# Layer four's attention: scores a unit ahead in four banks of their own, transposes in single banks

## The diff under test

The scores of unit n + 1 are issued at the end of step n and have banks 0 to 3 to themselves. The transposes of a unit go to four single banks out of the ring of banks 4 to 7, two of them ahead of a piece of `rest` and two behind it; ScalarE releases each after its own exponential. VectorE's copies of the values (`l3_vv`) and sums into x (`x_add`) come two steps of `rest` behind the products that they read, and hold their banks until then. The rate at which `rest` is advanced goes from 2.1 to 2.3 steps. `l3_scores` of VectorE and GpSimd is called `l3_masked`. The diff is cut to its core:

```diff
@@ -30,7 +30,7 @@
 
 L1_RATE, L1_SLACK = (0.7, 0.85, 0.85, 0.85), 1
 L2_SLACK, L2_SPACE = 2, (238, 18)
-L3_RATE, L3_SLACK = 2.1, 2
+L3_RATE, L3_SLACK = 2.3, 2
 L3_MLP2_SLACK, L3_MLP2_RATES = 12, (8.0, 9.5, 9.5)
 L3_MLP3_SLACK, L3_MLP3_RATE = 4, 2.3
...
@@ -325,8 +325,8 @@
 
         for i in range(2):
             self.pl.emit("x_add", key, i, g=g, src=(kind, src), events=events)
-            if kind == "side":
-                self.pl.free("side", src, i)
+            if kind == "side" or key[0][:2] == "l3":
+                self.pl.free(kind, src, i)
         return ("empty", kind, src, 1)
 
...
@@ -1137,9 +1137,10 @@
                 yield from pl.until(self.side)
                 pl.bank(self.side, "out32", t, h)
                 pl.emit("out32", t, h, w=W[w], over=("pool.l3_ao", n))
-                pl.free("out32", t, h)
                 yield
             pl.free("ao", t, by=("full", "out32", t, 1))
+            yield
+            yield
             self.x_done[g] = self.x_add(t, g, t, self.x_done[g], kind="out32")
             yield
 
...
@@ -1151,14 +1152,18 @@
                 yield from pl.until(self.misc)
                 pl.bank(self.misc, "rows", ("l3v", *t), h)
                 if kind == "a":
-                    pl.emit("l3_values", g, h, hs=("hs", u), hs_done=begun[t]["hs_done"], dst=("vv", t))
+                    pl.emit("l3_values", g, h, hs=("hs", u), hs_done=begun[t]["hs_done"])
                 else:
-                    pl.emit("rows2", ("l3v", *t), h, w="l3_w_kv", off=D, src=("ctx", g), src_done=None, dst_key=("vv", t))
+                    pl.emit("rows2", ("l3v", *t), h, w="l3_w_kv", off=D, src=("ctx", g), src_done=None, dst_key=None)
+                yield
+            for h in range(2):
+                yield
+                pl.emit("l3_vv", t, h)
                 pl.free("rows", ("l3v", *t), h)
-                yield
             if kind == "a":
                 pl.free("hs", u, by=("full", "rows", ("l3v", *t), 1))
             ready[t] = ("empty", "rows", ("l3v", *t), 1)
+            yield
 
         def norm2(g):
 
...
@@ -1187,13 +1192,18 @@
 
         def scores(n):
             kind, g, b = self.units[n]
-            pl.slot(sm, "sm", n)
+            while (kind, g) not in begun:
+                next(rest)
             pl.bank(four, "four", "l3", n, 0)
             pl.emit("l3_scores", n, **begun[kind, g])
-            pl.free("four", "l3", n, 0)
             if b == GB - 1:
                 pl.free("qp", (kind, g), by=("full", "four", "l3", n, 0))
                 pl.free("kT", (kind, g), by=("full", "four", "l3", n, 0))
+
+        def masked(n):
+            pl.slot(sm, "sm", n)
+            pl.emit("l3_masked", n)
+            pl.free("four", "l3", n, 0)
 
         def shifted(n):
             kind, g, b = self.units[n]
...
@@ -1203,12 +1213,15 @@
             if kind == "b" and b == GB - 1:
                 pl.free("mask2", g, by=("dve.l3_shift:b", n))
 
-        def probs(n):
-            pl.slot(pt, "pt", n)
-            pl.bank(four, "four", "l3", n, 1)
-            pl.emit("l3_probs", n)
-            pl.free("four", "l3", n, 1)
-            pl.free("sm", n, by=("full", "four", "l3", n, 1))
+        def probs(n, half):
+            if half == 0:
+                pl.slot(pt, "pt", n)
+            for r in (2 * half, 2 * half + 1):
+                pl.bank(over, "probT", n, r)
+                pl.emit("l3_probs", n, r)
+                pl.free("probT", n, r)
+            if half == 1:
+                pl.free("sm", n, by=("full", "probT", n, 3))
 
         def over_v(n, j):
             kind, g, b = self.units[n]
...
@@ -1260,11 +1273,10 @@
                 due -= 1.0
                 next(rest, None)
 
+        scores(0)
         for n in range(N + 2):
             if n < N:
-                while self.units[n][:2] not in begun:
-                    next(rest)
-                scores(n)
+                masked(n)
             fill()
             if n >= 2:
                 while self.units[n - 2][:2] not in ready:
@@ -1273,14 +1285,18 @@
                 over_v(n - 2, 1)
             fill()
             if 1 <= n <= N:
-                probs(n - 1)
+                probs(n - 1, 0)
             fill()
+            if 1 <= n <= N:
+                probs(n - 1, 1)
+            if n + 1 < N:
+                scores(n + 1)
             if n < N:
                 shifted(n)
             fill()
         attention.close()
-        probs_done, over_done = ("full", "four", "l3", N - 1, 1), ("full", "over", "l3", N - 1)
-        self.mlp_tiles("l3e", scope, (probs_done, probs_done, over_done, ("pool.l3_scores", N - 1)))
+        probs_done, over_done = ("full", "probT", N - 1, 3), ("full", "over", "l3", N - 1)
+        self.mlp_tiles("l3e", scope, (probs_done, probs_done, over_done, ("pool.l3_masked", N - 1)))
...
@@ -1748,17 +1764,12 @@
                                    scale=self.parity[:, i:i + 1], bias=self.l3_qb[:, "ab".index(kind), i, j:j + 1])
             ins.then_inc(bk.slot.empty, 1)
 
-        def l3_probs(n):
-            bk, pt = use["four", "l3", n, 1], use["pt", n]
+        def l3_probs(n, r):
+            bk, pt = use["probT", n, r], use["pt", n]
             q.wait_ge(*pl.event(pt.before))
             table(ACT.Exp)
-            for r in range(4):
-                if r < 3:
-                    q.wait_ge(sem("pe.l3_probs"), 3 * n + r + 1)
-                else:
-                    q.wait_ge(*pl.event(("full", "four", "l3", n, 1)))
-                ins = e.activation(pt.t[:, r, :], bk.t[:, r, :], ACT.Exp, scale=float(DH) ** -0.5)
-            ins.then_inc(bk.slot.empty, 1)
+            q.wait_ge(*pl.event(("full", "probT", n, r)))
+            e.activation(pt.t[:, r, :], bk.t, ACT.Exp, scale=float(DH) ** -0.5).then_inc(bk.slot.empty, 1)
 
         def l3_shift(n):
 
...
@@ -2154,23 +2167,22 @@
             for i in range(2):
                 heads = bk.t[:, 2 * i:2 * i + 2, :].rearrange("p r (x t) -> p (r x) t", t=S)
                 e.tensor_tensor(sm.t[:, 8 * i:8 * i + 8, :], heads, mask.unsqueeze(1).to_broadcast([P, 8, S]), ALU.mult).then_inc(
-                    sem("dve.l3_scores:a") if i == 0 else bk.slot.empty, 1)
+                    sem("dve.l3_masked:a") if i == 0 else bk.slot.empty, 1)
 
         def l3_shift(n):
 
             sm, mx = use["sm", n].t, use["rowmax", n]
-            q.wait_ge(*pl.done("pool.l3_scores:a", n))
+            q.wait_ge(*pl.done("pool.l3_masked:a", n))
             q.wait_ge(*pl.event(mx.before))
             e.tensor_reduce(mx.t[:, 0:8], sm[:, 0:8, :], AX.X, ALU.max, negate=True).then_inc(sem("dve.l3_shift:a"), 1)
             q.wait_ge(*pl.done("dve.l3_shift:a", n))
             e.tensor_tensor(sm[:, 0:8, :], sm[:, 0:8, :], mx.t[:, 0:8].unsqueeze(2).to_broadcast([P, 8, S]), ALU.add).then_inc(
                 sem("dve.l3_shift:s"), 1)
-            q.wait_ge(*pl.done("pool.l3_scores", n))
+            q.wait_ge(*pl.done("pool.l3_masked", n))
             e.tensor_reduce(mx.t[:, 8:16], sm[:, 8:16, :], AX.X, ALU.max, negate=True).then_inc(sem("dve.l3_shift:b"), 1)
 
-        def l3_values(g, h):
-            f, bk = pl.info["l3_values", g, h], use["rows", ("l3v", "a", g), h]
-            two_parities(bk, use[f["dst"]], h, ("full", "rows", ("l3v", "a", g), h))
+        def l3_vv(t, h):
+            two_parities(use["rows", ("l3v", *t), h], use["vv", t], h, ("full", "rows", ("l3v", *t), h))
 
         def l2_v(tgt, b):
             bk, v = use["l2_v", tgt, b], use["V", tgt]
...
@@ -2570,20 +2582,19 @@
                                    start=True, stop=True, tile_position=(32 * r, 0), skip_group_check=True)
             ins.then_inc(bk.slot.full, 1)
 
-        def l3_probs(n):
+        def l3_probs(n, r):
             sm = use["sm", n].t
-            bk = fill("four", "l3", n, 1)
-            for r in range(4):
-                q.wait_ge(*pl.done("dve.l3_shift:s" if r < 2 else "act.l3_shift", n))
-                for x in range(4):
-                    ins = e.transpose(bk.t[:, r, x * S:(x + 1) * S], sm[:, 4 * r + x, :], self.ident[:])
-                ins.then_inc(sem("pe.l3_probs") if r < 3 else bk.slot.full, 1)
+            q.wait_ge(*pl.done("dve.l3_shift:s" if r < 2 else "act.l3_shift", n))
+            bk = fill("probT", n, r)
+            for x in range(4):
+                ins = e.transpose(bk.t[:, x * S:(x + 1) * S], sm[:, 4 * r + x, :], self.ident[:])
+            ins.then_inc(bk.slot.full, 1)
 
         def l3_over(n, j):
             kind, g, b = self.units[n]
             pt, vv = use["pt", n].t, use["vv", (kind, g)].t
             q.wait_ge(*pl.event(pl.info["l3_over", n, j]["v_done"]))
-            q.wait_ge(*pl.event(("empty", "four", "l3", n, 1)))
+            q.wait_ge(*pl.event(("empty", "probT", n, 3)))
             bk = fill("over", "l3", n) if j == 0 else use["over", "l3", n]
             for i in range(2):
                 for r in range(4):
```

(12 more changed lines are left out.)

## The program it belongs to

```python
def attention(q, k, v, mask):              # 16 heads of 16
    scores = jnp.einsum('bhqd,bhkd->bhqk', q, k) / jnp.sqrt(jnp.float32(HD))
    scores = scores * mask - 10000.0 * (1.0 - mask)
    probs = jax.nn.softmax(scores, axis=-1)
    return jnp.einsum('bhqk,bhkd->bhqd', probs, v)
ln_out = layernorm(hidden_states, ln1_s, ln1_b)
q, k, v = jnp.split(ln_out @ w_qkv + b_qkv, 3, axis=-1)
x = hidden_states + merge_heads(attention(..., ltor_mask)) @ w_ao + b_ao
q = layernorm(x, ln2_s, ln2_b) @ w_q + b_q
k, v = jnp.split(encoder_states @ w_kv + b_kv, 2, axis=-1)
x = x + merge_heads(attention(..., cross_mask)) @ w_co + b_co
return x + gelu(layernorm(x, ln3_s, ln3_b) @ w1 + b1) @ w2 + b2
```

## Baseline

| | |
|---|---|
| median of 3 runs | 2088.03 us (2087.43 to 2091.12) |
| profiled execution, own time | 2083.72 us |
| its span | 2082.0 us |
| mean granted TensorE clock, share of full | 0.966 |
| TensorE busy, share of the span | 1866.2 us, 90% |
| VectorE | 1156.5 us, 56% |
| ScalarE | 971.2 us, 47% |
| GpSimd | 778.5 us, 37% |

### One profiled run, no edit

One profiled execution on the slowest core, in us unless ns is written; L12 is line 12 of the kernel. 1 busy time (PEld: TensorE's weight loads), 2 busy tenths in 40 slices (PEclk: granted clock), 3 DMA queues, 4 the chain that ended last, 5 costly groups with the idle time before them and its releaser, 6 DMA issues.

```text
span 2082.0 us, 38463 instructions
## 1 busy us (share of the span) xinstructions
PE 1866.2 (90%) x15569; PEld 1585.0 (76%) x15569; DVE 1156.5 (56%) x2107; ACT 971.2 (47%) x2550; POOL 778.5 (37%) x819
## 2 busy tenths in 40 slices
PE   6788887798999999999999999999998788888798
PEld 4566665687888888888888888888877566666587
DVE  4444544445555555556675555556544676777743
ACT  4243343334444444444444444444444466675633
POOL 3322232222342524344253343425231466675500
PEclk9899999899999999999999999999999899989899
DMA  3000001100222323132221322222120000000000
GB/s 111 11 7 2 7 2 42 47 3 11 51 57 46 67 36 77 36 61 47 41 62 36 67 46 57 56 44 54 44 82 1 11 1 2 6 1 7 1 21 21
DMA packets 163201, 71.98 MB, mean 35 GB/s; under 512 B 136512, under 2 KB 154576, under 8 KB 163024
## 3 DMA queue, kind: packets, MB, share of 16 engines
q1 hardware_dynamic: 150672, 50.64, 12.2%
q10 hardware_dynamic: 12352, 18.88, 2.9%
HBM read 33.84 MB, written 2.10 MB: 17 GB/s over the span
## 4 chain that ended last, share of the span: by engine, by line
PE 75%; DVE 10%; ACT 9%; issue 3%; POOL 2%; DMA 1%; SPq 0%; ACTq 0%; DVEq 0%; POOLq 0%
PE ps_high L197 40%; PE ps_four L197 7%; PE ps_four L2655 5%; PE ps_four L2643 5%; PE ps_four L2447 2%; PE ps_high L2539 2%; ACT l_pt L1718 1%; PE ps_high L2430 1%; PE ps_four L2455 1%; ACT l_prob L1814 1%; PE ps_high L2468 1%; ACT l_pt L1760 1%; PE ps_four L2569 1%; DVE l_sm L2156 1%; PE ps_high L2408 1%
## 5 line engine op out<-in xcount | busy, mean ns | idle before, releaser
L1824 ACT ACTIVATE l_ao<-ps_four,columns 128x512 fp32r<-128x512 f32 x128 | 87.9, 687 | 388.5 <-PE ps_four L2655 377.7
L1606 POOL TENSOR_TENSOR l_prob<-l_prob,l_mx 128x516 f32<-128x516 f32 x128 | 134.0, 1047 | 311.2 <-DVE l_mx L2198 311.2
L1814 ACT ACTIVATE l_prob<-ps_four,l_mx 128x129 f32<-128x129 f32 x512 | 181.4, 367 | 122.6 <-DVE l_mx L2191 122.5
L197 PE MATMUL ps_high<-l_hT,l_wq 128*128 128x512 f32 x768 | 211.0, 410 | 2.1 <-DVE l_hT L2079 2.1
L197 PEld LDWEIGHTS ps_high<-l_wo,l_ao 128*128 128x128 f32 x1536 | 197.6, 190 | 10.6 <-issue 0.7
L197 PE MATMUL ps_high<-l_wo,l_ao 128*128 128x256 f32 x1536 | 202.4, 281 | 0.0
L197 PE MATMUL ps_high<-l_wv,ctxT 128*128 128x512 f32 x768 | 200.7, 396 | 1.4 <-ACT l_qT L1795 1.4
L197 PE MATMUL ps_high<-ctxT,l_wk 128*128 128x512 f32 x768 | 198.3, 393 | 0.0
L1572 POOL TENSOR_TENSOR l_sm<-l_sm,l_mask 128x1024 f32<-128x1024 f32 x64 | 150.3, 2370 | 120.7 <-DVE l_sm L2156 120.6
L2204 DVE COPY l_planes<-l_prob 128x1024 uint16<-128x1024 uint16 x128 | 88.8, 694 | 148.7 <-POOL l_prob L1606 148.7
L197 PEld LDWEIGHTS ps_high<-ctxT,l_wk 128*128 128x128 f32 x768 | 144.6, 188 | 33.7 <-DVE l_V L2179 0.4
(11 more groups left out here) (295 smaller groups left out, 3857.2 us busy)
## 6 DMA issues: line engine op xcount, KB each, us to landing
l_staging<-in_L_xattn_wv ACTq DMA_DIRECT2D x8, 512.0 KB, 4.1
l_staging<-in_L_xattn_wk ACTq DMA_DIRECT2D x8, 512.0 KB, 4.3
l_staging<-in_L_xattn_wq ACTq DMA_DIRECT2D x8, 512.0 KB, 4.0
l_staging<-in_L_xattn_wo ACTq DMA_DIRECT2D x8, 512.0 KB, 3.9
ctx_tok<-in_ctx SPq DMA_DIRECT2D x8, 256.0 KB, 3.2
x_tok<-in_x SPq DMA_DIRECT2D x4, 512.0 KB, 5.1
l_raw_w<-in_L_xattn_mlp_w SPq DMA_DIRECT2D x2, 1024.0 KB, 7.5
l_planesT<-l_planes SPq DMA_TRANSPOSE x128, 3.1
```

Source lines behind the costliest of these rows:

```text
L197: ins = e.matmul(out, a, b, start=start and i == 0, stop=stop and i == 2, skip_group_check=not check)
L1606: e.tensor_tensor(pr[:, :, 0:S + 1], pr[:, :, 0:S + 1], mx[:, 3, :].unsqueeze(2).to_broadcast([P, GB, S + 1]), ALU.mult).then_inc(sem("poo ...
L1814: ins = e.activation(pr.t[:, b, 0:S + 1], banks[b // 2].t[:, (b % 2) * (S + 2):(b % 2) * (S + 2) + S + 1], ACT.Exp, bias=mx[:, 1, b:b + 1] ...
L1824: e.activation(ao.t[:, 0, :], bk.t, ACT.Identity, bias=self.cols(f"L2_xattn_bv{at + 1}")[:, hd:hd + 1]).then_inc(sem("act.l2_values"), 1)
```

## Forecast, written ahead of the run

No engine was taken as full; after bank waits go, VectorE's loop (8.1 to 8.9 us) and TensorE's 8.5 give 9.5 us a unit. Saving 0.9 us 31 times, 28 us, gives 2088 - 28 = 2060 us, range 2038 to 2084.

## On the chip

Change in run time: -0.29%.

| | before | after |
|---|---|---|
| median, 19 runs each | 2087.49 us (2081.10 to 2093.79) | 2082.18 us (2075.95 to 2088.79) |
| ratio after / before | | 0.9971, 95% interval 0.9961 to 0.9982 |
| profiled execution, own time | 2083.72 us | 2084.22 us |
| its span | 2082.0 us | 2082.5 us |
| from the first to the last of 32 maskings in it | 321.8 us | 317.5 us |

A forecast was written before the change was run, and what follows sets the result against it.

The forecast's parts named there:

- Which waits go: In layer four's attention, TensorE's waits for VectorE's multiply (36.3 us) and ScalarE's exponentials (20.5 us), together 57 us, both vanish.
- Scores a unit ahead: In layer four's attention, scores keep the four banks and go a unit ahead, so VectorE finds them ready.
- VectorE's loop of 8.1 us: Per attention unit, VectorE's own loop from one multiply's start is what is left: 8.1 us, or to 8.9 with other work.
- 9.5 us a unit: Layer four's attention: VectorE at 8.1 to 8.9 and TensorE at 8.5 don't both run full; 0.9 us saved 31 times.
- The other side: In attention, TensorE waits for banks and normalisations at group turns: 10.9 us a unit, 2103 us; slower by over 0.2%, chance 0.12.
- The side: For the whole kernel, faster by over 0.2%, chance 0.82; within 0.2%, chance 0.06.

## Afterwards

### Why the prediction was wrong

The main cause: the waits that the change removed were replaced by others where one group of sequences gives way to the next; there a step is held up by a lump of TensorE's work or by a stall in the fixed queues. In the attention of layer four, from the first to the last of VectorE's 32 maskings (31 steps from one unit's masking to the next), VectorE waited 82.6 us before and 82.6 us after. The stretch went from 321.8 to 317.5 us, where 28 us less had been forecast, and the kernel from 2087.5 to 2082.2 us.

- **Which waits go.** It was said that TensorE's 36.3 us of waiting for VectorE's multiply and 20.5 us for ScalarE's exponentials, both from sharing four banks, would vanish. They did, and 55.3 of these us lay between the 32 maskings. TensorE's idle time between those maskings still went only from 64.6 to 58.9 us (321.8 - 257.2 and 317.5 - 258.6), since it now waits elsewhere, 20.7 us of it for ScalarE's part of a normalisation.
- **Scores a unit ahead.** Right: with the scores put back to the start of their own step the kernel took 2094.7 us, 12.5 more than the changed one, and VectorE waited 34.9 us for scores and not 13.6. VectorE does not find them always ready, as was said.
- **VectorE's loop of 8.1 us.** Right as the least step, 8.1 us in every kernel. It was the least step before as well, so the loop was no new bound.
- **The step that failed: 9.5 us a unit.** This term, 0.9 us saved in each of 31 steps, was taken and not worked out; it allowed for two engines near to full, but not for what happens at the turns of groups. It measured 10.24 us (317.5 / 31), 0.14 saved. The first 20 steps did take 9.5 us each, 190.2 in all and 15.5 less than before, but as a mean of steps from 8.1 to 12.6, so that the number fits is partly luck. The last 11 took 127.3, 11.6 each, and lost 11.2.
- **What those steps were: TensorE's lumps.** Side work comes in lumps when a group turns over. In 12 of the 31 steps, 131.4 us, TensorE had under 0.5 us of idle time, so these are bound by its work and not by VectorE's loop; the longest took 14.7 us with TensorE busy for all of it. With every step as long as TensorE's work in it, and at least 8.1 us, the stretch would be 294.3 us, an estimate from the trace. That is near to the forecast's 293.8 (321.8 - 28), so the forecast left no room for a single stall.
- **What those steps were: stalls.** Two could be taken out alone. ScalarE's second half of a normalisation stood behind a unit's shift, and GpSimd's next mask addition waited behind the bias sum that needs that half: two steps of 14.8 and 14.7 us. With both halves side by side the kernel took 2076.3 us, 5.9 less. With the rate of the side work alone put back to 2.1, both steps fell to 8.1 us, so the raised rate had made this stall; but the first 20 steps grew by 6.6 us, and the kernel took 2081.6, as the changed one. And the copies of values held banks for longer, so that an output product waited 5.3 us in a step of 16.5: with copies and sums right behind their products it took 2076.2 us, 6.0 less, though the delay was a part of the change. With both it took 2070.2 us, 12.0 less by medians, 8.5 less by the steps of the attention.
- **The other side.** Banks held longer and stalls at the turns of groups were named as the strongest way to a slower kernel, at 10.9 us a unit. That mechanism came about, at 10.24 us, beside the forecast gain, and took most of it; the forecast had set the two against each other instead of adding them up. The side was right, faster by 0.3% with an interval that reaches down to 0.2%, but the size, 1.3%, was not.
- **What stays open.** Even with both alterations the 31 steps take 309.0 us, 15 more than the forecast's 293.8. Steps of 11 to 16 us remain. In one of them VectorE's sums into x wait 3.04 and 0.97 us for TensorE, which is busy throughout, as in the kernel after:

```profile
1829.37 2.36 DVE L2169 TENSOR_TENSOR l_sm<-ps_four,l_mask 128x1024 f32<-128x1024 f32 x2 [0.29 <-PE ps_four L2581]
1834.76 0.69 DVE L2105 TENSOR_TENSOR x_tok<-x_tok,ps_high 128x512 f32<-128x512 f32 x1 [3.04 <-PE ps_high L2480]
1836.42 0.69 DVE L2105 TENSOR_TENSOR x_tok<-x_tok,ps_high 128x512 f32<-128x512 f32 x1 [0.97 <-PE ps_high L2480]
```

The trace suggests that another begins with the normalisation's power behind GpSimd's mask addition; GpSimd's bias sum moved later did not cure it (2073.4 us, not told apart from the kernel without that move). No run here isolates the power, or spreads TensorE's lumps over more steps.

### What to carry to other kernels

A wait that an engine shows may be the shadow of another engine's loop: before taking it as a gain, add up busy time and waits of the engine with the longest loop, and ask which of its waits go. Side work that comes in lumps is costed by the steps in which it falls, one by one, from the starts of one recurring instruction, not as an average over all: a step lasts at least as long as the fullest engine's work in it (here 14.7 us of TensorE's against a loop of 8.1). When engines run fixed queues, a change of order or rate moves short dependent pieces (here a normalisation through three engines) behind long ones, so a gain in the steady steps has to be checked against the turns.

### What the runs showed of the hardware

VectorE's addition of row maxima (two operands in SBUF) took 1.22 us where GpSimd had no mask addition running and 2.10 to 2.17 us in the 21 of 32 cases where one was under way for its first 1.0 to 1.1 us; its total fell from 58.7 to 56.0 us (31 each) with the change, since more of them fell clear of GpSimd, and this is 2.7 of the 4.5 us that VectorE's busy time lost:

```profile
1840.39 1.23 DVE L2179 TENSOR_TENSOR l_sm<-l_sm,l_mx 128x1024 f32<-128x1024 f32 x1
1862.34 2.13 DVE L2179 TENSOR_TENSOR l_sm<-l_sm,l_mx 128x1024 f32<-128x1024 f32 x1
```

The Trainium skill, in "SBUF — State Buffer", section "SBUF: two separate sides", says that a VectorE operation with two SBUF inputs and a GpSimd operation that reads SBUF share a port pair which the one that starts first holds for its whole instruction, while the other is blocked. By that rule the second row, which began 1.05 us before GpSimd's mask addition ended, should take about 2.27 us (1.05 + 1.22, an estimate); it took 2.13, so the trace agrees but for 0.14 us.

The same program took from 2075.95 us at a mean granted clock of 0.967 to 2088.79 us at 0.960, a spread of 12.8 us that is larger than the effect of the change; only the medians of 19 runs and the steps inside the attention tell it.
